# Products of r with the decay powers move from GpSimd to the vector engine

### What does this kernel compute?

```python
def step(state, inp):
    rc, kc, vc = inp
    att = rc @ kc
    yc = att * Wmat @ vc + rc @ state * wb
    new_state = ws * state + kc * wk @ vc
    return (new_state, yc)
...
x = x + attn(cond(x, itok, weights), ...)
x = x + ffn(laplacian_step(x, zX, zY, zR), ...)
```

### Which lines change?

`r_decay` is issued by DVE. For c = 1, 2, 3 it stands directly in front of the four masks of chunk c. Its wait for the evacuation of r (`s_pev`) is dropped, since the masks of chunk 0 stand ahead of it and depend on it; its other waits are the same. GpSimd keeps the scatters, and in the last body its row sums.

```diff
+            def r_decay(b, c):
+
+                if c == 1 and (b - 2).exists():
+                    dve.wait_ge(s_log, (b - 2).at(4, 4))
+                if c >= 3:
+                    dve.wait_ge(s_inter, b.at(3, c - 2))
+                else:
+                    wait(dve, s_inter, b.at(3, 0))
+                dve.tensor_tensor(rdec[:, c % 2, :, :], kr[:, 1, :, c * P:(c + 1) * P], rpow[:], ALU.mult).then_inc(s_rdec, 1)
+
...
                 for c in range(KT):
+                    if c > 0:
+                        r_decay(b, c)
                     for i in range(G):
                         mask(b, c, i)
...
-            def r_decay(b, c):
-
-                pool.wait_ge(s_pev, b.at(16, 12))
-                if c == 1 and (b - 2).exists():
-                    pool.wait_ge(s_log, (b - 2).at(4, 4))
-                if c >= 3:
-                    pool.wait_ge(s_inter, b.at(3, c - 2))
-                else:
-                    wait(pool, s_inter, b.at(3, 0))
-                pool.tensor_tensor(rdec[:, c % 2, :, :], kr[:, 1, :, c * P:(c + 1) * P], rpow[:], ALU.mult).then_inc(s_rdec, 1)
-
...
-                r_decay(b, 1)
-                r_decay(b, 2)
                 if lap:
                     scatter(b - 2)
-                r_decay(b, 3)
```

### What did one profiled run look like?

How to read it: one execution, slowest core, us unless ns; L and a number is a source line. 1 busy time by engine, 2 the same in 40 slices (tenths; PEclk the granted TensorE clock), 3 DMA queues, 4 the chain that set the end, 5 groups by cost and what they waited for, 6 DMA issues and landing times.

```text
span 1075.5 us, 18234 instructions
## 1 busy us (share of the span) xinstructions
PE 973.8 (91%) x7232; PEld 734.7 (68%) x7232; DVE 717.5 (67%) x1441; ACT 500.7 (47%) x807; POOL 144.8 (13%) x106
## 2 busy tenths in 40 slices
PE   6889999999999999999999999999766399999992
PEld 2665786678677767767776776677545288888881
DVE  2775753793888488577938875794897446565541
ACT  3753752663475347337623843573361044444520
POOL 0003010000200010020001001100304103353522
PEclk9899999999999999999999999999787589999997
DMA  7008304002301410230042014002512254757643
GB/s 260 32 32 336 145 1 139 1 1 99 119 1 40 138 41 1 79 138 2 1 125 92 1 40 144 35 1 98 197 41 98 84 210 89 245 136 247 113 52 39
DMA packets 38978, 99.32 MB, mean 92 GB/s; under 512 B 5890, under 2 KB 6146, under 8 KB 34802
## 3 DMA queue, kind: packets, MB, share of 16 engines
q1 hardware_dynamic: 30034, 70.82, 19.1%
q0 software_dynamic: 8864, 27.40, 10.3%
HBM read 58.23 MB, written 35.78 MB: 87 GB/s over the span
## 4 chain that ended last, share of the span: by engine, by line
PE 63%; DVE 18%; ACT 8%; issue 4%; DMA 4%; SPq 1%; POOL 1%; ACTq 0%; DVEq 0%; POOLq 0%
PE bank L485 14%; PE bank L487 13%; PE bank L486 13%; PE bank L494 8%; PE bank L578 3%; DMA xw<-in_wcond 3%; PE bank L669 2%; PE bank L610 2%; ACT mix_hi L889 2%; DVE mixed_even L1175 2%; PE bank L655 2%; DVE zt L1377 2%; DVE mix_lo L1181 2%; ACT mixed_even L879 2%; PE bank L792 1%
## 5 line engine op out<-in xcount | busy, mean ns | idle before, releaser
L485 PE MATMUL bank<-mix_hi,p_hi 128*128 128x512 f32 x384 | 156.9, 408 | 12.6 <-DVE mix_lo L1181 8.3
L487 PE MATMUL bank<-mix_hi,p_lo 128*128 128x512 f32 x384 | 150.6, 392 | 0.0
L486 PE MATMUL bank<-mix_lo,p_hi 128*128 128x512 f32 x384 | 150.4, 392 | 0.0
L494 PE MATMUL bank<-xw 128*128 128x512 f32 x224 | 104.8, 605 | 3.0 <-DMA xw<-in_wcond 3.0
L1600 POOL TENSOR_TENSOR rdec<-kr,rpow 128x512 f32<-128x512 f32 x24 | 31.3, 1329 | 559.0 <-PE bank L578 473.1
L1331 DVE TENSOR_TENSOR att<-bank,decay 128x512 f32<-128x512 f32 x128 | 81.3, 681 | 22.2 <-PE bank L610 18.0
L485 PEld LDWEIGHTS bank<-mix_hi,p_hi 128*128 128x128 f32 x384 | 72.6, 189 | 34.3 <-DVE mix_lo L1181 13.4
L1650 POOL DMA_INDIRECT out_rows<-res,tok_i x32 | 68.3, 2134 | 142.3 <-DVE res L1548 135.0
L487 PEld LDWEIGHTS bank<-mix_hi,p_lo 128*128 128x128 f32 x384 | 72.4, 189 | 15.8
L486 PEld LDWEIGHTS bank<-mix_lo,p_hi 128*128 128x128 f32 x384 | 72.8, 190 | 12.6
L494 PEld LDWEIGHTS bank<-xw 128*128 128x128 f32 x224 | 39.8, 190 | 49.8 <-issue 41.0
(11 more groups left out here) (183 smaller groups left out, 2176.7 us busy)
## 6 DMA issues: line engine op xcount, KB each, us to landing
w_raw<-in_w SPq DMA_DIRECT2D x16, 1024.0 KB, 10.7
slots<-du POOLq DMA_DIRECT2D x8, 1032.0 KB
rows_sb<-slots SPq DMA_DIRECT2D x8, 1032.0 KB, 4.7
xw<-in_x SPq DMA_DIRECT2D x32, 256.0 KB, 3.0
xw<-in_wcond SPq DMA_DIRECT2D x32, 256.0 KB, 3.6
x1h<-in_x SPq DMA_DIRECT2D x8, 1024.0 KB, 4.9
out_rows<-x1h SPq DMA_DIRECT2D x8, 1024.0 KB
x1h<-x1h SPq DMA_DIRECT2D x16, 224.0 KB
```

The lines of the kernel that those rows point to most:

```text
L485: pe.matmul(dst, lhs_hi, rhs_hi, start=start, stop=False)
L486: pe.matmul(dst, lhs_hi, rhs_lo, start=False, stop=False)
L487: return pe.matmul(dst, lhs_lo, rhs_hi, start=False, stop=stop)
L494: last = pe.matmul(dst[:], xw[:, 0, r, m * P:(m + 1) * P], xw[:, 1, r, :], start=r == 0, stop=r == KT - 1)
```

### How long did it take before?

| | before |
|---|---|
| time, median of 3 | 1081.4 us (1077.97 to 1082.67) |
| the profiled execution | 1077.34 us, span 1075.5 us |
| PE busy | 973.8 us (91%) |
| DVE busy | 717.5 us (67%) |
| ACT busy | 500.7 us (47%) |
| POOL busy | 144.8 us (13%) |
| `rdec` on POOL (L1600) | 24 instructions, 31.3 us, mean 1329 ns |
| masks on DVE (L1331) | 128 instructions, 81.3 us, mean 681 ns |
| chain that ended last | PE 63%, DVE 18%, ACT 8% |

### What was predicted before the run?

Six of eight attention stages were taken as bound by TensorE, only the last body's by DVE. Terms of -0.9 us (last body) and -0.5 us (middle bodies) gave 1081.4 - 1.4 = 1080.0 us, range 1076.0 to 1083.5 us.

### Did it help?

Run time went up by 4.1%.

The changed kernel took 1124.34 us (median of four runs, 1122.68 to 1126.13) where the kernel before took 1080.65 us; the ratio is 1.0406 with a 95% interval of 1.0376 to 1.0436. It is 43.7 us slower. The profiled execution of after took 1126.13 us with a span of 1124.3 us. Between the two traces the gap is 48.8 us, since the profiled execution of before (1077.34 us) was quicker than all its timed runs and that of after the slowest of its kernel.

The account below looks back on a forecast made before the run.

Parts of the forecast that it names:

- TensorE waits little for the vector engine in the middle bodies: Middle bodies: DVE gains about as much as in the last, but TensorE waits little for it; 0.1 us a body allowed.
- a product costs DVE about 0.6 us and the three 2.0 us with their waits: DVE, each body: three added 128x512 products, 0.68 us singly or 0.6 in a row, cost 2.0 us with waits.
- GpSimd's products hold DVE up by 1.9 and 1.0 us in the last body: Last body: GpSimd's first two products delay DVE by 1.9 us, the third by 1.0; 2.9 us come back.
- the group of four taken as the measure: DVE's four small products beside GpSimd's third product: 2.15 us against 1.13 us two chunks later, giving the 1.0 us hold.
- the net is -0.9 us in the last body and -0.5 us in the middle ones: Whole run: 2.0 - 2.9 = -0.9 us on the last body's chain, -0.5 us in middle bodies, nothing in the first; sum -1.4 us.
- a result on the other side: No GpSimd hold: last body pays 2.0 us, middle ones some 0.5 each, about 1086 us; slower by over 0.5%: chance 0.06.

### Why was the prediction wrong?

The forecast was 1080.0 us, no change that matters, and the measured time 1124.34 us.

The main cause: the third product of a body, which TensorE must have before it goes on in chunk 3, was put behind the normalization of chunk 1 and two mix tiles in DVE's program. TensorE waits about 4.5 us for it in every body, 36.0 us in all by its waits, and in the seven bodies ahead of the last it then runs the next matmuls at first at half the clock, which costs 1.2 to 2.8 us a body and 14.9 us together. With that product alone issued one chunk earlier, everything else as in the change, the kernel took 1075.49 us, 0.9983 of the kernel before. With all products left on GpSimd and only the third held back to the same point, it took 1135.71 us, where the kernel before took 1077.85 us beside both.

Step by step:

- That TensorE waits little for the vector engine in the middle bodies, so that the three products cost nothing there: this is the step that failed. It is true of the profile before, but it is a statement about the old order. A wait that has 6.9 us of slack doesn't show in a list of waits, and the change used that slack up and 4.5 us more. The prediction counted how long DVE would work on the product and never asked when it would get to it, nor what TensorE needs the third product for: its wait stands ahead of the products of the masked scores of chunk 2, so it holds work that doesn't read it.
- That a product costs DVE about 0.6 us and the three 2.0 us with their waits: right but for the 0.1 us for the issue of each wait, which no run shows. They took 684 ns on average with their overlap, and two in a row 1.28 us; with the third issued early the three moved DVE's chain in the last body by 1.8 us.
- That GpSimd's products hold DVE up by 1.9 and 1.0 us in the last body, and that this comes back: right, though the group of four taken as the measure stands one chunk later and not two. DVE's two small router steps (L1271, L1272) went from 788 and 1021 ns on average to 192 and 183 ns, the group of four in the last body from 2.15 to 1.13 us, and DVE was busy 9.3 us less though it had 24 instructions more. When only the third product was held back on GpSimd, the group of four beside which it had run was quick again (1.14 against 2.92 us in a middle body) and the two router steps stayed slow. The Trainium skill, page "SBUF — State Buffer", section "SBUF: two separate sides", says that a DVE instruction with two inputs in SBUF and a GpSimd instruction that reads SBUF take one port pair in turns, each for its whole length. By that rule, the trace agrees: the step of 1.30 us lasted about as long as one product on GpSimd, 1.26 us.
- That the net is -0.9 us in the last body and -0.5 us in the middle ones (0.1 us for each of the six would be -0.6): only the first part is borne out, and only where the third product is early. By that kernel's trace DVE is through the masks of the last body 36.2 us after the router's first step, against 37.4 us before, so 1.2 us were won. In the middle bodies nothing was (the last body's router starts 1.7 us later than before, at 756.63 against 754.95 us). That this kernel came out 1.8 us faster (0.6 to 3.0 us), near the 1.4 us forecast for the change, is luck as far as the sum goes: its parts are others.
- That a result on the other side would come from GpSimd's hold not being real and DVE's load costing, about 1086 us: the wrong rival. It did say that the products stand where TensorE must not wait, but priced only their length. The hold was real and the load cost nothing that can be seen; the order did.
- The drop of the clock was in no term of the sum. With the wait filled by matmuls of no use, the clock stayed at its upper level, the matmuls behind it took 1.08 instead of 1.93 us, and the seven bodies took 14.6 us less, although the product came no sooner.

### What carries over to other kernels?

When an instruction moves to another engine, first write down between which instructions of the new queue it will stand and when that place comes up, and set it against the moment at which the consumer waits for it; only then count durations. Slack doesn't show in a list of waits: read it as the time from the producer's end to the consumer's start. Issue a product when its inputs and buffer are ready and the engine has room, not next to the work of the same index, and look at what else stands behind the consumer's wait, since that is held with it.

### What did the hardware show that was not expected?

- A wait of TensorE cost on average half as much again as it lasted. Seven waits of 4.5 us (31.4 us) were followed by 14.9 us of loss, 1.2 to 2.8 us each. After such a wait in a middle body the granted clock was 0.50, and 2.8 us were lost on the next three groups of matmuls; behind a wait of 0.9 us that followed 3.7 us of added work it was 1.00 and nothing was lost. The Trainium skill, page "TensorE: Matmul & The Clock Gate", section "What's actually happening", says that the lower clock is the resting state and activity lifts it. By that rule, the trace agrees: matmuls without any use kept the clock up.
- Moving three products per body from GpSimd to DVE made DVE's busy time shorter, 708.2 against 717.5 us, as part of the busy time of small DVE instructions had been standing still beside GpSimd's products.
- The end of the program, which no edit touched, took 264.6 to 265.3 us in three traces and 269.7 and 269.9 us in two; in its first stretch, with the same work, the granted clock was 0.76 to 0.77 in the three and 0.64 in the two. A few us between two kernels can come from there and say nothing of the change.
